# Adjacency load moved to ScalarE's queue, with the weight loads held until it has landed

**Trace summary.** The page is one execution under the profiler, slowest core; times in us unless marked ns, Lnnn a source line. Parts: engine busy times, 40 slices in busy tenths (PEclk is TensorE's granted clock), DMA queues, the critical chain, the costliest instruction groups (busy, mean ns, idle before and its releaser), DMA issues.

```text
span 932.6 us, 11954 instructions
## 1 busy us (share of the span) xinstructions
PE 926.1 (99%) x4107; PEld 767.3 (82%) x4107; DVE 705.3 (76%) x1244; ACT 492.5 (53%) x812; POOL 23.8 (3%) x27
## 2 busy tenths in 40 slices
PE   9999999999999999999999999999999999999997
PEld 8888888888888888888888888888888888888886
DVE  6878877678777787778877688766887579866765
ACT  5555455555654455555654555545555555555543
POOL 3000000000000000000000000000000000000000
PEclk9999999999999999999999999999999999999999
DMA  6221332213322233232232322313233222331112
GB/s 226 91 91 50 124 143 91 90 67 134 113 90 102 77 113 112 90 113 89 90 135 87 116 76 104 135 71 109 90 112 135 70 87 90 135 121 60 46 46 91
DMA packets 55503, 93.55 MB, mean 100 GB/s; under 512 B 7232, under 2 KB 40512, under 8 KB 55360
## 3 DMA queue, kind: packets, MB, share of 16 engines
q1 hardware_dynamic: 55488, 93.35, 27.9%
HBM read 44.05 MB, written 40.89 MB: 91 GB/s over the span
## 4 chain that ended last, share of the span: by engine, by line
PE 98%; DMA 1%; DVE 0%; ACT 0%; issue 0%; SPq 0%; DVEq 0%
PE bank L353 97%; DMA adj_rows<-in_adj 1%; PE bank L415 1%; PE bank L388 0%; PE bank L399 0%; DVE h_last L756 0%; DVE cand L754 0%; DVE x_out L762 0%; PE bank L366 0%; ACT cand L634 0%; PE bank L375 0%; SPq L219 0%; DVEq L753 0%
## 5 line engine op out<-in xcount | busy, mean ns | idle before, releaser
L827 DVE TENSOR_TENSOR rh<-r_buf,hf 128x512 f32<-128x512 f32 x96 | 65.7, 691 | 131.7 <-ACT r_buf L591 131.7
L353 PE MATMUL bank<-adjT_hi,hn_hi 128*128 128x512 f32 x376 | 146.3, 389 | 0.0
L353 PE MATMUL bank<-adjT_lo,hn_hi 128*128 128x512 f32 x376 | 146.3, 389 | 0.0
L353 PE MATMUL bank<-adjT_hi,hn_lo 128*128 128x512 f32 x376 | 146.3, 389 | 0.0
L615 ACT ACTIVATE cand<-bank,gate_bias 128x512 f32<-128x512 f32 x94 | 64.9, 690 | 98.0 <-PE bank L353 97.9
L514 ACT ACTIVATE a_hi<-bank 128x512 fp32r<-128x512 f32 x96 | 56.7, 592 | 109.8 <-PE bank L353 108.9
L591 ACT ACTIVATE r_buf<-bank,gate_bias 128x512 f32<-128x512 f32 x96 | 66.2, 690 | 68.7 <-PE bank L353 68.7
L645 DVE TENSOR_TENSOR a_lo<-bank,a_hi 128x512 fp32r<-128x512 f32 x96 | 65.5, 683 | 43.1 <-ACT a_hi L514 43.1
L514 ACT ACTIVATE u_kept<-bank 128x512 f32<-128x512 f32 x96 | 57.5, 599 | 72.9 <-PE bank L353 72.9
L769 DVE TENSOR_TENSOR cand<-z_buf,cand 128x512 f32<-128x512 f32 x94 | 63.0, 670 | 26.7 <-ACT cand L615 26.6
L353 PEld LDWEIGHTS bank<-adjT_lo,hn_hi 128*128 128x128 f32 x376 | 70.6, 188 | 14.7
(11 more groups left out here) (106 smaller groups left out, 1861.9 us busy)
## 6 DMA issues: line engine op xcount, KB each, us to landing
h_bounce<-h_blocks SPq DMA_DIRECT2D x47, 512.0 KB, 2.6
h_nodes<-h_bounce SPq DMA_DIRECT2D x188, 128.0 KB, 2.8
x_in<-in_x SPq DMA_DIRECT2D x16, 512.0 KB, 4.3
x_out<-x_in SPq DMA_DIRECT2D x16, 512.0 KB, 2.8
f_bounce<-f_blocks SPq DMA_DIRECT2D x15, 512.0 KB, 2.6
f_feats<-f_bounce SPq DMA_DIRECT2D x60, 128.0 KB, 2.8
out<-x_out SPq DMA_DIRECT2D x14, 512.0 KB, 2.7
w_rows<-in_L_gnn_w_w SPq DMA_DIRECT2D x3, 512.0 KB, 8.3
```

The source lines that it names most:

```text
L353: last = pe.matmul(dst[:, :], w, m, start=start and i == 0, stop=stop and i == len(passes) - 1, skip_group_check=onto)
L827: dve.tensor_tensor(rh[:, c, :], r_buf[:, c, :], hf[s][:, c, :], ALU.mult).then_inc(rh_ready, 1)
```

**Timings so far.**

| what | value |
|---|---|
| time, median of 3 | 934.37 us (934.23 to 934.48) |
| the profiled execution's own time | 934.48 us |
| its span | 932.6 us |
| TensorE busy (PE) | 926.1 us, 99% |
| VectorE busy (DVE) | 705.3 us, 76% |
| ScalarE busy (ACT) | 492.5 us, 53% |
| GpSimd busy (POOL) | 23.8 us, 3% |
| chain that ended last, TensorE's share | 98% |
| chain, wait for the adjacency's load | 1% |
| granted TensorE clock | 0.9 or more of full speed in all 40 slices |

**Reference program.**

```python
h = relu(layernorm(x))
for _ in range(3):
    a = einsum('nm,bmd->bnd', adj, h)
    av = concatenate([a, a], axis=-1)
    z = sigmoid(av @ w3.T + w3_b + h @ u3.T + u3_b)
    r = sigmoid(av @ w4.T + w4_b + h @ u3.T + u3_b)
    hv = tanh(av @ w5.T + w5_b + (r * h) @ u5.T + u5_b)
    h = (1 - z) * h + z * hv
out = x + h
```

**Patch.** ScalarE issues the load of the adjacency as its first instruction. SyncE issues x of graph 0, waits until the adjacency has landed, and then issues the rest in the same order as before.

```diff
--- before.py
+++ after.py
@@ -286,7 +286,7 @@
                     store_and_refill(p, 0)
 
             load_x(0, 0)
-            sp.dma_start(adj_rows[:, :, :], adj.rearrange("(q k) n -> q k n", k=M)).then_inc(adj_loaded, 16)
+            sp.wait_ge(adj_loaded, 16)
             load_weight("u3", u3_w)
             load_weight("w4", w4_w)
             load_x(0, 1)
@@ -508,6 +508,7 @@
 
         @block.scalar
         def _(act):
+            act.dma_start(adj_rows[:, :, :], adj.rearrange("(q k) n -> q k n", k=M)).then_inc(adj_loaded, 16)
             act.wait_ge(half_ready, 1)
             act.activation(warm[:, :], minus_half[:, 0:1], ACT.Sigmoid)
             def copy(dst, src):
```

**Predicted.** TensorE was taken to set the end, its work filling 98% of the chain. A 1.3 us delay of x less 0.7 us of slack made 0.6 us later: 934.9 us, range 934.2 to 936.0.

**Effect.** New time over old: 1.0043, so close to no change.

The changed kernel took 938.63 us (median of 6, 936.55 to 939.93), the kernel before 934.28 us beside it (934.23 to 934.48). The ratio is 1.0043, with an interval of 1.0033 to 1.0053: slower by about 4.3 us. The prediction had 934.9 us and a range of 934.2 to 936.0 us, so the time lies outside it. It had given 0.09 to "slower by over 0.2%". The profiled execution took 938.2 us, its span is 936.4 us against 932.6 us before.

A forecast was written before the change was run, and what follows sets the result against it.

The forecast's parts named there:

- The gain, at most 0.1 us: Opening: the adjacency lands earlier, but 23 warming transposes hold TensorE until 6.71 us, so at most 0.1 us is gained.
- The earlier landing: Opening loads: x and the adjacency together, 1.57 MB at 390 to 430 GB/s, in at about 6.0 to 6.3 us.
- The held weights cost nothing: Weights issued from about 6.3 instead of 1.7 us lose some 2 us of transfer time; none of this reaches TensorE.
- The delay of x, put at 1.3 us: Opening loads: sharing engines evenly with the adjacency, x ends after 0.52 MB more at 0.40 MB per us, 1.3 us later.
- The slack of 0.7 us: First normalised parts of x: ready at 7.34 us, taken by TensorE at 8.04 us; only delay beyond 0.7 us counts.
- The clock: TensorE after its warming: idle over 1 us, it returns to 225 ns per transpose, against about 120 ns later.
- the way to the other side: Rival, slower by over 0.2%: x almost as late as the adjacency, TensorE idles and slows, about 936.8 us; chance 0.09.

**Why the prediction was wrong.**

The main cause: the move to a second queue, with both loads issued at the same moment (0.74 and 0.75 us), made x 2.9 us late (7.17 instead of 4.24 us). TensorE then stood idle for 2.06 us, and after that its granted clock was 0.50 for some 3 us. Issuing the adjacency 0.28 us later on the same second queue, and nothing else, brought x back to 3.99 us and the time to 934.36 us, against 934.51 us for the kernel before.

**The gain, at most 0.1 us: right.** The prediction said that an earlier adjacency can't be used, because the 23 warming transposes run until 6.71 us. With the adjacency issued 0.28 us later it was there at 6.4 us, x was on time, and the kernel took 934.36 us against 934.51 us for the one before, a ratio whose interval (0.9989 to 1.0008) holds 1. In its trace the first aggregate products start 0.14 us earlier than before (9.74 against 9.88 us), which the times can't resolve. The earlier landing itself, expected at 6.0 to 6.3 us, did not come in the changed kernel: TensorE started on the adjacency at 6.97 us, before at 6.81 us.

**The held weights cost nothing: right.** With the hold put in and the adjacency left on SyncE's queue, the kernel took 934.44 us against 934.48 us. GpSimd's sums of the weights began 1.9 us later (12.44 instead of 10.58 us), and TensorE's chain did not move.

**The delay of x, put at 1.3 us: this is the step that failed.** It measured 2.93 us. The prediction let both loads share the engines evenly in bytes, with no start-up loss. The trace shows turns by the packet: 98 packets of the adjacency and 102 of x from 3 to 6 us, at 8 KB and 4 KB each, 0.80 MB to 0.42 MB. Both have 144 packets, so x ended only when everything had been moved, 1.57 MB instead of 1.05 MB; at 0.4 MB per us that is 1.3 us more. With the adjacency cut into packets of 4 KB the turns were 88 to 82 and x was ready at 6.34 us instead of 7.17 us. The Trainium skill has this rule in "DMA: Bandwidth & Descriptors", section "Queues, rings and completion order": each engine goes round between the queues that have work, packet by packet, and a packet there typically has 9 to 17 descriptors. The one-for-one counts agree with the turns but not with packets of that size: by what the profile counts as a packet, each load has 144 for all 16 engines, nine for one.

The rest of the delay is in the start: from 1 to 3 us the changed kernel moved 0.18 MB, the kernel before 0.35 MB, and 17 packets of the adjacency went ahead of 10 of x. The missing 0.17 MB are another 0.4 us, and 1.3 + 1.3 + 0.4 = 3.0 us. Why the start is slow with two transfers issued together is open. So is why 0.28 us between the issues ended the turn-taking: then 131 packets of x had moved up to 3.4 us and 2 of the adjacency.

**The slack of 0.7 us: right.** The prediction let TensorE take the first normalised half of x at 8.04 us, 0.7 us after it was ready at 7.34 us. x came 2.93 us later, and TensorE took the half 2.23 us later: 2.93 - 0.7.

**The clock: left out of the sum, and it was the usual case.** The prediction named it as the way to the other side, tied it to an idle time of over 1 us, and gave it 936.8 us and a chance of 0.09. Five of the changed kernel's six runs took over 938 us. With 18 unused transposes in the idle time, x just as late and the clock at 1.00, the kernel took 936.79 us instead of 938.63 us, so the clock costs 1.8 us in the median and the idle time 2.3 us. The mechanism was right, but the 936.8 us were 1.8 us too low: what was measured is 2.2 us of delay and the clock on top. The delay alone would already have left the range, with 934.4 + 2.2 = 936.6 us. In the trace the same piece of the chain, from the first normalised half to the first aggregate products, took 3.47 us instead of 1.84 us.

**The spread.** The runs of the changed kernel lie between 936.55 and 939.93 us. The shortest has a mean granted clock of 0.999 and lies at what the idle time alone gives; the longest has 0.994. With the idle time filled the spread was 936.61 to 936.99 us. This points to how long the clock stays low, which would differ from run to run; only one run of each kernel has a trace, so it is not shown directly. The Trainium skill, in "TensorE: Matmul & The Clock Gate", Part 1, has the number of slow products at the start of a kernel vary between runs of one kernel; here the slow products come after an idle time.

With 2.93 us for the delay of x and the 1.8 us of the clock, the sum would have been 2.93 - 0.7 + 1.8 = 4.0 us, 938.3 us.

**What to carry to other kernels.**

Two loads that are needed at about the same time did best here on one queue in the order of need, or on two with the urgent one issued 0.28 us ahead. Issued at the same moment on two queues they shared by packets and not by bytes, so the load with the smaller packets lost; count both in the rows of the queues. Before a load is moved, work out the slack of the load beside it as well, and price a wait of TensorE with the clock that it may lose afterwards: here 2.2 us of waiting cost 4.3 us.

**What the runs showed of the hardware that was not expected.**

- 0.28 us in the issue of a load moved the landing of another by 3.2 us (7.17 to 3.99 us). Issued together, 16 packets of the adjacency moved up to 2.4 us, as many as there are DMA engines, and none of x. Issued 0.28 us later, none of the adjacency's moved up to 3 us and 2 up to 3.4 us.
- With the load of the adjacency behind ScalarE's first activation in the program, ScalarE issued it at 1.02 us, while its table was loading from 0.74 to 2.02 us and the activation ran at 2.04 us. To put a load behind an activation does not by itself hold it back.
- TensorE idle for 2.06 us, between 8.2 and 10.27 us, was followed by a granted clock of 0.50. In the profiled run with packets of 4 KB two shorter idle times came before it, 1.06 us before the adjacency and 0.67 us before x. In the one with packets of 2 KB one idle time of 1.26 us was followed by no fall.
- The warming transposes come 225 ns apart (5.17 us for 23), while the granted clock is shown as 1.00 there. In the changed kernel four transposes under a clock of 0.50 took 0.85 us, 212 ns each. So the clock shown for the start of a trace does not tell the pace.
